# Sixteen batches of attention and feed-forward: the loop over the batches written out, work placed in other slots

**Profile.** How to read it: one execution, slowest core, us unless ns; L and a number is a source line. 1 busy time by engine, 2 the same in 40 slices (tenths; PEclk the granted TensorE clock), 3 DMA queues, 4 the chain that set the end, 5 groups by cost and what they waited for, 6 DMA issues and landing times. The chain is left out here.

```text
span 1571.8 us, 27625 instructions
## 1 busy us (share of the span) xinstructions
PE 1369.2 (87%) x6514; PEld 648.9 (41%) x6624; DVE 1375.1 (87%) x4058; ACT 1200.2 (76%) x1603; POOL 1281.5 (82%) x1193
## 2 busy tenths in 40 slices
PE   2766899899989989898998999899899989989886
PEld 1322344343444434444443444434444444434343
DVE  2989999899999989999998999999899999998720
ACT  2455778788797888888788888878888888878842
POOL 1788888889888888888888898888989888989910
PEclk9987899999999999999999999999999999999999
DMA  2432322213221221222122122222312222221100
GB/s 66 140 75 58 75 55 55 72 31 80 65 70 56 58 76 32 74 71 67 54 57 78 35 74 71 55 64 56 78 39 75 71 65 52 66 66 42 31 1 14
DMA packets 145213, 95.00 MB, mean 60 GB/s; under 512 B 102608, under 2 KB 134608, under 8 KB 145104
## 3 DMA queue, kind: packets, MB, share of 16 engines
q1 hardware_dynamic: 145104, 93.97, 23.3%
HBM read 83.21 MB, written 10.75 MB: 60 GB/s over the span
## 5 line engine op out<-in xcount | busy, mean ns | idle before, releaser
L851 POOL TENSOR_TENSOR logits<-max_row,logits 128x512 f32<-128x512 f32 x928 | 1178.8, 1305 | 139.5 <-ACT max_row L881 89.9
L663 DVE CUSTOM_DVE_ANT_0 logits<-s_bank,coeff 128x512 f32<-128x512 f32 x1024 | 697.5, 681 | 0.0
L644 DVE TENSOR_SCALAR coeff<-brow,bcol 128x516 bf16<-128x516 bf16 x1024 | 484.9, 474 | 88.0 <-PE s_bank L448 45.2
L890 ACT ACTIVATE probs<-logits 128x1024 f32<-128x1024 f32 x512 | 527.1, 1055 | 34.5 <-POOL logits L851 33.1
L448 PE MATMUL s_bank<-mov_stack,stat_stack 128*128 128x512 bf16 x914 | 342.7, 396 | 125.4 <-DVE rowmax L663 63.1
L448 PEld LDWEIGHTS s_bank<-mov_stack,stat_stack 128*128 128x128 bf16 x1024 | 96.0, 98 | 474.6 <-DVE rowmax L663 262.2
L881 ACT COPY max_row<-s_bank 128x512 f32<-128x512 f32 x256 | 149.7, 585 | 160.3 <-PE s_bank L456 159.8
L477 PE MATMUL aux_bank<-probs,v_pad 128*32 128x512 f32 x2048 | 263.3, 610 | 5.0 <-ACT probs L890 2.3
L578 PE MATMUL f_bank<-hid_a,h_sb 128*128 128x512 f32 x512 | 244.5, 599 | 14.8 <-DVE hid_a L755 14.8
L588 PE MATMUL f_bank<-hid_b,h_sb 128*128 128x512 f32 x512 | 241.5, 594 | 1.4 <-ACT hid_b L970 1.4
L456 PE MATMUL s_bank<-ident,rowmax 128*128 128x128 f32 x1024 | 162.3, 283 | 2.7 <-DVE rowmax L663 1.8
(11 more groups left out here) (85 smaller groups left out, 1146.7 us busy)
## 6 DMA issues: line engine op xcount, KB each, us to landing
brow<-bucket_scratch SPq DMA_DIRECT2D x64, 516.0 KB
mov_stack<-q_scratch SPq DMA_DIRECT2D x64, 288.0 KB
stat_stack<-q_scratch SPq DMA_DIRECT2D x192, 96.0 KB
q_scratch<-q_parts SPq DMA_DIRECT2D x48, 128.0 KB, 3.1
x_in<-in_x SPq DMA_DIRECT2D x16, 256.0 KB, 2.8
x_res<-in_x SPq DMA_DIRECT2D x16, 256.0 KB, 2.8
out<-ffn SPq DMA_DIRECT2D x16, 256.0 KB, 2.3
h_sb<-in_h1T SPq DMA_DIRECT2D x1, 1024.0 KB, 8.2
```

The source lines that it names most:

```text
L644: nc.vector.tensor_scalar(coeff[:, k % 3, :].rearrange("p (r n) -> p r n", r=ROW_RUNS), brow[:, h // 4 % 2, h % 4, :, 0:RUN], bcol[:, t, h ...
L663: nc.vector.tensor_tensor_reduce(out=logits[:, k % RING, :], in0=tile_bank(k)[:], in1=coeff[:, k % 3, 0:SEQ], scale=float(E) ** -0.5, scal ...
L851: nc.gpsimd.tensor_tensor(logits[:, k % RING, :], max_row[:, h % 2, :], logits[:, k % RING, :], ALU.subtract).then_inc(below_max_done, 1)
L890: nc.scalar.activation(probs[:, h // 4 % 2, h % 4, t:t + 2, :], logits[:, k % RING:k % RING + 2, :], ACT.Exp, scale=-1.0).then_inc(probs_d ...
```

**Starting point.**

- median of 3 runs: 1574.31 us (1573.46 to 1575.32)
- the profiled execution: its own time, span: 1573.63 us, 1571.8 us
- VectorE busy: 1375.1 us, 87%
- TensorE busy (matmuls): 1369.2 us, 87%
- GpSimd busy: 1281.5 us, 82%
- ScalarE busy: 1200.2 us, 76%
- mean granted TensorE clock: 0.977 of full speed
- share of the 16 DMA engines, DMA queue of the kernel: 23.3%

**Task.**

```python
def attention(x):                       # H = 16, NB = 64, NH = 6, E = 128
    q = (x @ Wq.T + bq).reshape(B, S, H, Dh)
    v = (x @ Wv.T + bv).reshape(B, S, H, Dh)
    proj = einsum('bshe,en->bshn', concat([q, ones]), hyperplanes)
    buckets = einsum('bshn,n->bsh', proj >= 0, 2 ** arange(NH))
    scores = einsum('bhsd,bhtd->bhst', q, q) / sqrt(E)
    same = b_hs[:, :, :, None] == b_hs[:, :, None, :]
    attn = softmax(scores * (NB - 2 + same))
    return einsum('bhst,bhtd->bhsd', attn, v)

def ffn(x):                             # hidden size 512
    h = silu(x @ w1.T * s1) * (x @ w2.T * s2)
    h = gelu(h @ h1.T * t1)
    h = gelu(h @ h2.T * t2)
    return h @ w3.T * s3

x = x + layernorm(attention(layernorm(x)))
x = x + layernorm(ffn(layernorm(x)))
```

**Change tried.** The loop over iterations 2 to 13 is a Python loop now, so that the body is written out 12 times in each engine's program, and batch numbers, addresses and the values of waits are constants there. A seventh head, 7, 13 and 15 beside 0, 1, 6 and 12 in place of 8, 12 and 15, has one tile of its four subtracted by VectorE rather than by GpSimd. In SyncE's program, the load of the next `x` goes behind the stack loads of quad 1, and its wait for the last store's landing is gone. The numbers of many slots change: those of the feed-forward part by 0 to 3 slots, the last of the four steps of weighing the values by 1, and single steps of the other parts. All other numbers that stood in the code have a name now; those that change beside the ones in the diff are, old to new:

- VectorE: statistics of `x` 29 to 28, their moments 30 to 32, `proj` 23 to 21, bucket sum 26 to 28, `q_low` 30 to 32, statistics at the end 56 to 55
- GpSimd: `x_rstd` 37 to 39
- ScalarE: `x` normalised 42 to 47, `qT` 52 to 51, `q_high` 58 to 53, `q_middle` 24 to 26, bucket cast 27 to 29, `brow16` 40 to 41, `v_pad` 15 to 14, normalised attention 22 to 21, `ynT` 37 to 36, end normalised 59 to 60, `y1_kept` 14 to 12; GpSimd's other steps and silu (41 and 49) stay
- TensorE: queries 54 to 53, `proj` 23 to 21, bucket row 36 to 38

```diff
@@ -51,11 +51,12 @@
 
 
 GATE_SLOTS = (39, 40, 47, 48)
-UP_SLOTS = (41, 45, 53, 55)
-FIRST_HIDDEN_SLOTS = (57, 57, 57, 58, 63, 65, 65, 65, 65, 65, 67, 69, 69, 70, 71, 72)
+UP_SLOTS = (41, 45, 51, 52)
+FIRST_HIDDEN_SLOTS = (57, 57, 57, 58, 61, 63, 65, 65, 65, 66, 67, 69, 69, 71, 71, 71)
 SECOND_HIDDEN_SLOTS = (78, 79, 81, 81, 82, 82, 83, 83, 85, 87, 88, 88, 88, 88, 94, 94)
-MULTIPLY_SLOTS = (44, 45, 54, 54)
-OUTPUT_SLOTS = (97, 98, 98, 99)
+SILU_SLOTS = (41, 49)
+MULTIPLY_SLOTS = (44, 45, 51, 54)
+OUTPUT_SLOTS = (98, 98, 99, 99)
 FIRST_GELU_SLOTS = (65, 73)
 SECOND_GELU_SLOTS = (85, 96)
 
@@ -68,15 +69,60 @@
 MAX_LAG = 6
 
 
-PV_LAGS = (26, 27, 28, 28)
+PV_LAGS = (26, 27, 28, 29)
 COPY_LAG = 29
 TRANSPOSE_LAG = 32
 DIVIDE_LAGS = (31, 32)
 SHARED_LAG = 4
+
...
 EXP_LAG = 11
 S_BANKS = 4
-SHARED_HEADS = (0, 1, 6, 8, 12, 15)
+SHARED_HEADS = (0, 1, 6, 7, 12, 13, 15)
 RING = 16
 
 
@@ -300,7 +346,7 @@
             iteration(-1, query=True, project=True, attend=False, feed=False, finish=False)
             iteration(0, query=True, project=True, attend=True, feed=False, finish=False)
             iteration(1, query=True, project=True, attend=True, feed=True, finish=False)
-            with eng.Fori(2, BATCH - 2) as i:
+            for i in range(2, BATCH - 2):
                 iteration(i, query=True, project=True, attend=True, feed=True, finish=True)
             iteration(BATCH - 2, query=False, project=True, attend=True, feed=True, finish=True)
             iteration(BATCH - 1, query=False, project=False, attend=True, feed=True, finish=True)
@@ -359,7 +405,7 @@
 
             def iteration(i, query, project, attend, feed, finish):
                 p, b, f, g = i + 1, i, i - 1, i - 2
-                if query and project:
+                if query and project and not attend:
 
                     sp.wait_ge(xnT_psum, p + 1)
                     apart(sp)
@@ -370,6 +416,11 @@
                         sp.wait_ge(logits_done, b * TILES)
                         apart(sp)
                     load_stacks(b, 1)
+                    if query:
+
+                        sp.wait_ge(xnT_psum, p + 1)
+                        apart(sp)
+                        sp.dma_start(x_in[:], x_view[p + 1]).then_inc(x_loaded, 16)
                     if not feed:
                         load_ffn_weights()
 
@@ -407,10 +458,6 @@
                     load_stacks(p, 0)
                 if finish:
                     store_output(g)
-                if finish and query:
-
-                    sp.wait_ge(out_stored, 16 * (g + 1))
-                    apart(sp)
 
             stages(sp, iteration)
             sp.wait_ge(out_stored, 16 * BATCH)
@@ -486,7 +533,7 @@
                 last.then_inc(o_psum, 1)
 
             def query_step(p, k, attend):
-                if k == 51:
...
@@ -690,14 +737,14 @@
                         ALU.mult).then_inc(att_done, 1)
 
             def query_step(p, k):
-                if k == 29:
+                if k == X_STATS_SLOT:
                     dve.wait_ge(x_loaded, 16 * (p + 1))
                     moments(x_in, x_stats, x_mv, x_stats_done, x_mv_done, 0, p + 1)
...
@@ -904,19 +951,19 @@
                 nc.scalar.copy(oT[:], aux_bank[:]).then_inc(oT_done, 1)
 
             def query_step(p, k):
-                if k == 42:
...
```

More of the change, by code:

```diff
@@ L75 @@
 SHARED_LAG = 4
+X_STATS_SLOT = 28
+X_MOMENTS_SLOT = 32
+X_RSTD_SLOT = 39
+X_NORM_SLOT = 47
+XNT_COPY_SLOT = 50
+XNT_SLOT = 51
+Q_COPY_SLOT = 51
+Q_SLOT = 53
+Q_HIGH_SLOT = 53
+V_SLOT = 19
+V_ADD_SLOT = 19
+Q_REST_SLOT = 19
+PROJ_SLOT = 21
+PROJ_ADD_SLOT = 21
+BITS_SLOT = 24
+Q_MIDDLE_SLOT = 26
+BUCKET_SLOT = 28
+BUCKET_CAST_SLOT = 29
+Q_LOW_SLOT = 32
+ROW_SLOT = 38
+ROW_COPY_SLOT = 41
+V_PAD_SLOT = 14
+ATT_STATS_SLOT = 17
+ATT_MOMENTS_SLOT = 18
+ATT_RSTD_SLOT = 20
+ATT_NORM_SLOT = 21
+RESIDUAL_SLOT = 24
+Y1_STATS_SLOT = 24
+Y1_MOMENTS_SLOT = 26
+Y1_RSTD_SLOT = 29
+Y1_NORM_SLOT = 33
+YNT_SLOT = 36
+YNT_COPY_SLOT = 36
+FFN_SLOT = 37
+END_STATS_SLOT = 55
+END_MOMENTS_SLOT = 55
+END_RSTD_SLOT = 57
+END_NORM_SLOT = 60
+Y2_SLOT = 62
+KEEP_SLOT = 12
 SUB_LAG = 8
@@ L488, in query_step @@
             def query_step(p, k, attend):
-                if k == 51:
+                if k == XNT_SLOT:
                     pe.wait_ge(xn_done, p + 1)
@@ L499, in query_step @@
                     last.then_inc(xnT_psum, 1)
-                if k == 54:
+                if k == Q_SLOT:
                     pe.wait_ge(xnT_done, p + 1)
@@ L504, in project_step @@
             def project_step(p, k, attend):
-                if k == 19:
+                if k == V_SLOT:
                     pe.wait_ge(q_done, p + 1)
@@ L513, in project_step @@
                     last.then_inc(v_psum, 1)
-                if k == 23:
+                if k == PROJ_SLOT:
                     pe.wait_ge(v_next_done, p + 1)
@@ L519, in project_step @@
                     last.then_inc(proj_psum, 1)
-                if k == 36:
+                if k == ROW_SLOT:
                     pe.wait_ge(consts_made, 5)
@@ L532, in ffn_step @@
             def ffn_step(f, slot, finish):
-                if slot == 36:
+                if slot == YNT_SLOT:
                     pe.wait_ge(yn_done, f + 1)
@@ L692, in query_step @@
             def query_step(p, k):
-                if k == 29:
+                if k == X_STATS_SLOT:
                     dve.wait_ge(x_loaded, 16 * (p + 1))
                     moments(x_in, x_stats, x_mv, x_stats_done, x_mv_done, 0, p + 1)
-                if k == 30:
+                if k == X_MOMENTS_SLOT:
                     moments(x_in, x_stats, x_mv, x_stats_done, x_mv_done, 1, p + 1)
             def project_step(p, k):
-                if k == 19:
+                if k == V_ADD_SLOT:
                     dve.wait_ge(v_psum, p + 1)
@@ L710, in project_step @@
                                             bv_sb[:].unsqueeze(1).broadcast_to([P, ST, E]), ALU.add).then_inc(v_next_done, 1)
-                if k == 23:
+                if k == PROJ_ADD_SLOT:
                     dve.wait_ge(proj_psum, p + 1)
@@ L716, in project_step @@
                                             ALU.add).then_inc(proj_done, 1)
-                if k == 24:
+                if k == BITS_SLOT:
                     dve.wait_ge(proj_done, p + 1)
@@ L722, in project_step @@
                                                    op0=ALU.is_ge, op1=ALU.mult).then_inc(bits_done, 1)
-                if k == 26:
+                if k == BUCKET_SLOT:
                     dve.wait_ge(bits_done, p + 1)
                     nc.vector.reduce_sum(bcol_next[:], proj[:].rearrange("p t n h -> p t h n"), AXIS_X).then_inc(bcol_next_done, 1)
-                if k == 19:
+                if k == Q_REST_SLOT:
                     dve.wait_ge(q_part_steps, 4 * p + 1)
                     nc.vector.tensor_tensor(q_rest[:], qT[:], q_parts[:, 0, :], ALU.subtract).then_inc(q_part_steps, 1)
-                if k == 30:
+                if k == Q_LOW_SLOT:
                     dve.wait_ge(q_part_steps, 4 * p + 3)
@@ L735, in feed_step @@
             def feed_step(f, k):
-                if k == 17:
+                if k == ATT_STATS_SLOT:
                     dve.wait_ge(att_done, QUADS * (f + 1))
                     moments(att, att_stats, att_mv, att_stats_done, att_mv_done, 0, 2 * f + 1)
-                if k == 18:
+                if k == ATT_MOMENTS_SLOT:
                     moments(att, att_stats, att_mv, att_stats_done, att_mv_done, 1, 2 * f + 1)
-                if k == 24:
+                if k == RESIDUAL_SLOT:
                     dve.wait_ge(normed_done, f + 1)
@@ L745, in feed_step @@
                     nc.vector.tensor_tensor(y1[:], y1[:], x_res[:], ALU.add).then_inc(y1_done, 1)
-                if k == 24:
+                if k == Y1_STATS_SLOT:
                     dve.wait_ge(y1_done, f + 1)
                     moments(y1, att_stats, att_mv, att_stats_done, att_mv_done, 0, 2 * f + 2)
-                if k == 26:
+                if k == Y1_MOMENTS_SLOT:
                     moments(y1, att_stats, att_mv, att_stats_done, att_mv_done, 1, 2 * f + 2)
@@ L759, in finish_step @@
             def finish_step(g, k):
-                if k == 37:
+                if k == FFN_SLOT:
                     dve.wait_ge(w3_psum, g + 1)
@@ L766, in finish_step @@
                                             w3s_sb[:].unsqueeze(1).broadcast_to([P, ST, E]), ALU.mult).then_inc(ffn_done, 1)
-                if k == 56:
+                if k == END_STATS_SLOT:
                     dve.wait_ge(ffn_done, g + 1)
                     moments(ffn, end_stats, end_mv, end_stats_done, end_mv_done, 0, g + 1)
-                if k == 56:
+                if k == END_MOMENTS_SLOT:
                     moments(ffn, end_stats, end_mv, end_stats_done, end_mv_done, 1, g + 1)
-                if k == 62:
+                if k == Y2_SLOT:
                     dve.wait_ge(end_normed_done, g + 1)
@@ L860, in iteration @@
                         subtract(f, k - SUB_LAG + TILES)
```

(36 more changed lines are left out.)

**Predicted.** VectorE was taken to set the pace, busy 93.4% mid-run, with TensorE close behind at 90.8. Sum: 1574.3 - 28.2 + 11.0 - 3 = 1554.1, said as 1554 us; more gain unlikely, and near 1589 if added score waits outweighed it.

**Effect.** Change in run time: -2.7%.

The median is 1530.92 us (1526.76 to 1533.61, 4 runs) against 1573.88 us of the kernel before: a ratio of 0.9725, with a 95% interval of 0.970 to 0.975. That is 43 us less, where 20 us less was forecast.

A forecast was written before the change was run, and what follows sets the result against it.

The forecast's parts named there:

- The back edge: Where the loop turns between batches: removing it saves 2.56 us at each of 11 edges, 28.2 us in all.
- The seventh shared head: One more subtraction on VectorE in each batch, 0.69 us each, costs up to 11.0 us over 16 batches.
- GpSimd's loss of a subtraction per batch: In each batch GpSimd does one subtraction less; as GpSimd isn't the limit, that gains nothing.
- The other slots: Moved steps keep their work's size and can only win VectorE's 45.2 us of waits for score tiles; 3 us gained.
- TensorE at over 90% had little room: In the middle of the run TensorE, busy 90.8%, can hardly be earlier, so the other slots get only 3 us.
- Loads of the stacks: Stack loads go out ahead of the load of x, a fraction of a microsecond earlier; counted as nothing.
- TensorE takes a part back: With VectorE's batch shorter, TensorE is busy for nearly all of it and its waits return part; more gain unlikely, no size.

**Why the prediction was wrong in size: moved steps were priced by VectorE's waits, and they changed how long its instructions take.**

The time was forecast to fall from 1574 to 1554 us and fell to 1531, by 43 us in place of 20. The direction was right.

**The main cause.** A little over half of the gain is the loop written out, which takes idle time off VectorE; the rest is that two of VectorE's instructions got shorter, because less of a GpSimd subtraction stood before them where they start. With nothing but the loop written out the kernel before took 1545.9 us, 23.6 us less than the 1569.6 us of the kernel before beside it. With the loop put back into the new kernel it took 1556.1 us, 25.2 us more than its 1530.9. The rest of the change gives another 15 us by the medians (1545.9 to 1530.9), and 19 us by the ratios to the kernel before that ran beside each (0.984 and 0.9725). In the traces the loop is VectorE's idle time, 196.7 us before and 171.4 us with the loop alone written out. From there to the new kernel the idle time stays (171.6 us), and its busy time falls from 1373.5 to 1360.2 us, which is all of the 13.1 us between these two executions. The subtraction for `q_low` took 26.9 us in its 16 places and takes 16.1; the add of `ffn` took 22.6 us and takes 11.0.

**The back edge, forecast 28.2 us.** The boundary was the right place, and the loop's term was about right by the runs, at 23.6 and 25.2 us, but in part by luck. The reading was wrong: 2.56 us was taken from one edge and multiplied by 11. Eight of the 11 edges cost 1.4 us more than a straight one, and only three cost 2.6; together 18.9 us. The waits had said so: 16.8 us in 11 places is 1.5 us each, and the rest was supposed to be a longer copy that is long in three of them. Beside the edges, TensorE's clock falls to half in the middle of 7 of the 12 loop batches before and of 4 of them with the loop written out; there the batches with a fall took 90.2 to 91.9 us, those without 88.9 to 89.7. That three falls less made up the other 5 us is likely, and not shown by a run of its own.

**The seventh shared head, forecast 11.0 us lost.** The price of the subtractions was right: 16 more of them took 11.2 us of VectorE. That GpSimd's loss of a subtraction per batch "gives nothing" was the step that failed. With six heads put back into the new kernel it took 1535.1 us against 1530.9: no gain, and the intervals allow no gain of 11 us. GpSimd, taken for an engine with room, is not free of VectorE: with 87 to 89% busy it has rows of subtractions without a gap, and some of VectorE's own steps that meet such a row get longer. With six heads the add of `ffn` took 1.0 us in place of 0.69, 4.1 us in all, and in the profiled execution a copy at the first boundary took 8.9 us in place of 0.6. Whether that copy is long in each execution is not known, so neither is what the seventh head gains in the steady batches: 88.5 us each with six heads and 88.1 with seven.

**The other slots, forecast 3 us.** "The other slots move work of the same size. They can only win VectorE's waits" failed as well: the work changed its size. A step on VectorE that starts while a GpSimd subtraction has 0.46 us left takes 1.0 us (`q_low` in the new kernel), and 1.8 us where a whole one comes before it. The seventh head and the other slots together were forecast to cost 8 us and gave 15 to 19; with 4 to 7 us of that for the head, 11 or 12 are left for the other slots, as the order of the loads gave nothing (1533.9 us against 1530.9 with the old order, at a ratio of 0.972 in both). That TensorE at over 90% had little room didn't hold either; it did the same work in shorter batches, at 94.3% in place of 90.8.

What one place is worth depends on what stands beside it. With the subtraction for `q_low` and the moments of `x` put back from slot 32 to 30, the new kernel took 1567.8 us, 37 us more, though no instruction was added. In the batch looked at TensorE then idles 2.9 us in place of 1.3, the granted clock falls to half, the transposes are 3.3 us late, SyncE issues the next stacks 3.2 us late behind them, and VectorE waits for them; the clock falls so in 10 of the 11 batches 2 to 12. These 37 us aren't what the new slots gained over the old ones: in the kernel before, slot 30 stood among other neighbours, as the 15 us show. Which of the many moved slots bring the gain was not tried one by one, nor which of these two steps costs the 37 us; the first output matmuls at 97 or 98 are not among them (1529.3 us).

**Loads of the stacks, forecast nothing.** Right. **TensorE takes a part back.** It didn't: VectorE's idle time stayed at 171 us, and batches 3 to 7 of the new kernel take 88.1 us each, with no fall of the clock.

**What to carry to other kernels.**

Count an edge or a wait in all its places before it is multiplied; the list of waits gives the total, and one instance may be the dear one. On two engines that wait for each other, a step's place can be worth more than its length: look for two steps in a row on one engine ahead of what the other waits for, and for a drop of the clock just behind. An engine that is "off the path" with gapless rows of work can still lengthen its neighbour's instructions: compare the time of the same instruction in both traces, beside the waits.

**What the runs showed of the hardware.**

Some of VectorE's instructions took longer while a GpSimd subtraction was under way. In each of the batches 4 to 13 of the kernel before the add of `ffn` began with a GpSimd subtraction under way and took 1.51 or 1.52 us, ending 0.55 us after that subtraction's end (0.96 to 0.98 us into the add); with GpSimd idle at its start, as in the new kernel, it took 0.69 us. A small copy took 0.2 us when the subtraction under way had under 0.1 us to go, and 1.3 us when it had 1.25. Once, with a row of 14 subtractions under way, it took 8.88 us. The Trainium skill, "SBUF — State Buffer", section "Who interferes with whom", says that a VectorE instruction with two SBUF inputs contends with a GpSimd one that reads SBUF, and that the one that comes later fully blocks. The add agrees: up to 0.98 us of blocking and then its work. So does the subtraction for `q_low`, which has two inputs in SBUF as well: in the new kernel it took 1.0 us and ended 0.55 us after the GpSimd subtraction under way, which had some 0.46 us left. The copy of 8.88 us, which has one input, ended with the whole row of them, not with one; what held it there no run shows.

A loop's edge held VectorE idle for 1.5 us on average in the kernel before (16.8 us in 11 edges) and for 2.7 us in the new one with the loop (29.3 us in 11). The Trainium skill, "Runtime: NRT & Kernel Launch", section "Instruction fetch mechanics", says that a taken branch to code outside the fetched window waits for that code. That the straight program has no such idle time agrees; no row here shows the fetch itself.
